# A transformer block with a routed feed-forward: token transposes moved from DMA to TensorE, expert weights gathered in two parts, loads reordered

## The chip, the cores and the metric

The program runs on all 8 cores of one Trainium2 chip. The metric is the device time of the slowest core in microseconds (us). Each core does half a sequence of one batch element, and no core talks to another, so the time of the program is that of whichever core loses most to waits.

## The reference

`x` has shape (4, 8192, 1024). With `xn = layernorm(x)` the program computes `x + s * silu(f)`:

```python
# s: linear attention and a dense feed-forward on xn
h = layer_norm(xn); q, k, v = split(h @ qkv_w.T)         # 16 heads of 64
q, k = elu(q) + 1, elu(k) + 1
kv = einsum('bhnd,bhne->bhde', k, v); ksum = k.sum(tokens)
attn = (q @ kv) / (q . ksum + 1e-6)
y1 = xn + attn @ proj_w.T + proj_b
s = y1 + gelu(layer_norm(y1) @ fc1_w.T + fc1_b) @ fc2_w.T + fc2_b
# f: mixture of experts on xn, 2 of 16 experts for a token
out = (silu(xn @ wg_s) * (xn @ wu_s)) @ wd_s             # 2 shared experts of 512
comb = top-2 of softmax(xn @ router_w), normalised
f = out + sum_e comb_e * (silu(xn @ wg_r[e]) * (xn @ wu_r[e])) @ wd_r[e]   # width 256
```

## The kernel before

A core owns 4096 tokens (32 tiles of 128) and also reads the other half of its sequence for the sums over keys and values. The program is one instruction stream for each engine, written out by hand. Marks (`count(...)`) and waits (`w.wait_ge(...)`) order the engines, and each engine works strictly in the order of its own stream, so an instruction that waits holds up all that is written behind it.

**Keys and values** (to about 600 us): for each of 64 tiles TensorE makes four products of 8 matmuls (L581) and accumulates `kv` (L603). During tiles 44 to 60 it also builds the list of which token sits in which slot of the routed work: for each of 64 columns (`slot_low`, L1791, on GpSimd, and `slot_high`, L1236, on VectorE) one-hot tiles `ohl` and `ohh` are made, and TensorE multiplies them (L691) a tile later. GpSimd makes both halves of `ohl` (L1797, L1799). At the end of this stage GpSimd makes the diagonal tile `dg` (`diag`, L1753) and loads the projection weights `wp` (L1830).

**Queries and projection** (to about 861 us): 76 steps. VectorE writes `y1`, ScalarE normalises it (`norm2`, L1616) into three rotating buffers `h2`, GpSimd makes the offset that `norm2` needs (`offset2`, L1772), and SyncE stores both to memory (L453, L456). `norm2` of a tile waits until the store of the tile three before has landed. GpSimd also loads the shared experts' weights; `wdsb` at step 60 (L1893). At step 67 it issues the gather of the tokens of routed tile 0, of the expert weights of routed tiles 0, 1 and 2, and of the tokens of tile 1 (L1875 to L1879); behind the loop follow the weights of tile 3 and the tokens of tiles 2 and on (L1897 to L1902). All DMAs that GpSimd issues go through one queue (q0 of the profile's page), those of SyncE through another (q1).

**Experts** (861 to 1543 us): RT = 79 routed tiles of 128 slots, each for one expert, and 96 units of the shared experts (`SHARED`, L159), each of 16 matmuls. The loop of TensorE for routed tile j is: gate and up of tile j (8 matmuls, L862), down of tile j-1 (4 matmuls, L881), turning the gathered tokens of tile j+1 (8 transposes, L850), one unit of the shared experts (L813 or L827), turning the routed hidden tile (2 transposes, L871), sometimes a second unit. Tiles are walked in four walks, each with its own weight buffer; the index of a gather points out of bounds where the expert stays the same, and then nothing is moved. One gather brings all 6144 columns of an expert (gate, up and down), is waited for by L862, and may only be issued when the down product that last used the buffer is done. From routed tile 55 on three walks are left, so the buffer comes free one tile later.

The shared experts read the own tokens transposed, 512 at a time (`xnt`, two buffers). These come from memory by DMA transposes that SyncE issues (`turn_x`, L438): groups 0 and 1 during the projection, groups 2 to 7 four transposes at a time from `after_unit` (L474), when the last gate unit that used the buffer is done. In the same SyncE stream stand the stores of the routed results `yr` (`store_y`, L460) and of the shared results `sh` (L472). ScalarE and VectorE write `yr` of tile j when the store of tile j-2 has landed (L1687, L1404). ScalarE's order for tile j is: silu of the routed gate, its half of `yr` of tile j-1, the copy of the turned tokens of tile j+1 (`xgt`, L1681), then the shared units.

ScalarE's first silu (L1665) waits for the last stores of `y1` and `h2`, because `sgs`, `sr`, `mr` and `xgt` lie in memory that those tiles used.

**Dense feed-forward** (1543 us to the end): 8 groups of 256 matmuls each for fc1 (L915) and fc2 (L933), and the final gate.

Of the kernel before, what the change touches and what calls it, by code (L numbers as in the profile page):

```python
# [192 lines left out]

def write_program(nc, count, stack, pb):
# [11 lines left out]
    wr = din("wr", [16 * 128, 6144])  # L206
# [134 lines left out]
    wrb += [Mem(nc, yreg + 48 * KB, yreg + 64 * KB).alloc("wrb2", [128, 6144], BF16)]  # L341
    xg = [Zc.alloc(f"xg{i}", [128, D], BF16) for i in range(4)]
    wrb += [Zc.alloc("wrb3", [128, 6144], BF16)]
# [4 lines left out]
    mrt = [Zc.alloc(f"mrt{i}", [128, 256], BF16) for i in range(2)]  # L348
    yr = [Zc.alloc(f"yr{i}", [128, D], BF16) for i in range(2)]
# [51 lines left out]
    def sync(e):  # L401
# [87 lines left out]

        for j in range(RT):  # L490
            if j >= 2:
                store_y(j - 2)
            for n in range(units_of(j - 1)[0] if j else 0, units_of(j)[0]):
                after_unit(SHARED[n])
# [45 lines left out]
    def tensor(t):  # L540
# [293 lines left out]

        def shared_unit(n):
            kind, g, q = SHARED[n]
            (gate_up if kind == "gu" else down)(n, g, q)

# [107 lines left out]
    def vector(v):  # L946
# [455 lines left out]
        def routed_out(j):  # L1402
            w.wait_ge("routed_down", j, 1)
            if j >= 2:  # L1404
                w.wait_ge("y_stored", j - 2)
            v.tensor_copy(yr[j % 2].ap()[:, 512:1024], pb[7][:, :]).then_inc(*count("dve", "y", j, 1))

        for n in range(FIRST_UNITS):
            shared_unit(n)
        for j in range(RT):  # L1410
# [7 lines left out]
            a, b = units_of(j)  # L1418
            shared_unit(a)
            w.wait_ge("mid_turned", j)  # L1420
            if j >= 2:
                w.wait_ge("routed_down", j - 2, 1)
            else:
                for k in range(4):
                    w.wait_ge("h2_stored", NO - 1 - k)
# [54 lines left out]
    def scalar(s):  # L1480
# [203 lines left out]
        def routed_out(j):  # L1684
            w.wait_ge("routed_down", j, 0)
            if j >= 2:
                w.wait_ge("y_stored", j - 2)  # L1687
            s.activation(yr[j % 2].ap()[:, 0:512], pb[6][:, :], AF.Copy).then_inc(
                *count("act", "y", j, 0))
# [41 lines left out]
    def gpsimd(g):  # L1731
# [59 lines left out]
        def slot_low(n):  # L1791

            i, low = n // 2, (4, 5)[n % 2]
            if n >= 8:
# [3 lines left out]
                            op1=ALU.mult).then_inc(*count("pool"))  # L1798
            g.tensor_scalar(ohl[n % 8].ap()[:, 128:256], iotab.ap(), a, c_of(C_PCOL),  # L1799
                            op0=ALU.is_equal, op1=ALU.mult).then_inc(*count("pool", "slot_low", n))  # L1800
# [9 lines left out]
        for t in range(4, NT):  # L1810
# [40 lines left out]
        def gather_weights(j):  # L1851
            if LAST_USE[j] is not None:
                w.wait_ge("routed_down", LAST_USE[j], 1)
            elif j == 0:
                w.wait_ge("fq", NG * 8 - 1)
            elif j == 3:
                w.wait_ge("y1_stored", NO - 4)
                w.wait_ge("h2", NO - 4)
            g.indirect_dma_start(  # L1859
                out=wrb[BUF[j]].ap(), out_offset=None, in_=wr,  # L1860
                in_offset=bass.IndirectOffsetOnAxis(ap=widx.ap()[:, TILE[j]:TILE[j] + 1], axis=0),
                bounds_check=last_weight, oob_is_err=False).then_inc(
                *count(f"wr_load{BUF[j]}", "wr", j, by=16))

        for s in range(NSTEP + 2):
# [25 lines left out]
            if s == 60:  # L1891
                w.wait_ge("y1", 47)
                g.dma_start(out=_t3(wdsb.ap(), D), in_=_rows(wds)).then_inc(  # L1893
                    *count("wd_load", "wd_loaded", by=16))
# [74 lines left out]
def _host_layout(inputs):  # L1969
# [6 lines left out]
    def rep(a):  # L1976
# [35 lines left out]
        wr=wr.reshape(16 * 128, 6144),  # L2012
# [34 lines left out]
```

## Time and profile before

| | us |
|---|---|
| median of 3 runs | 2445.44 (2442.46 to 2461.25) |
| the profiled execution's own time | 2441.35 |
| span of its slowest core (core 7) | 2439.8 |
| spans of all cores | 2387.8 to 2439.8 |

The span runs from a core's first to its last instruction. The profiled execution is 1.55 us longer than the span of its slowest core, and 4.09 us under the median.

### The profile page before, as it was taken

To read this page: it belongs to the slowest core of one execution; us is meant where nothing else is said; L and a number is where in the kernel's file an instruction comes from. 1 tells how busy PE (TensorE), PEld (TensorE's weight loads), DVE (VectorE), ACT (ScalarE), POOL (GpSimd) and SP (SyncE) were. 2 spreads that over 40 slices of the span, in tenths; PEclk is the share of its full clock that TensorE was granted. 3 is DMA by queue.
4 is the path that set the end of the run, shared out by engine and by line. 5 is a ranking of instruction groups with operands and counts; after the bars stand their busy time and mean duration, and the time that the engine had idled before them with its cause. 6 is when DMAs were issued, how large, how long until landed. Compare 5 with 4: busy or idle time off the path is not lost.

```text
span 2439.8 us, 33621 instructions; the slowest of 8 cores (2387.8 to 2439.8 us)
## 1 busy us (share of the span) xinstructions
PE 2249.9 (92%) x11607; PEld 1057.1 (43%) x11607; DVE 1055.7 (43%) x1729; ACT 836.2 (34%) x1357; POOL 634.4 (26%) x612
## 2 busy tenths in 40 slices
PE   4899999898799949919999999999999999999998
PEld 1355544444344424404444444444444444444443
DVE  4667778665898812202222222132415041322414
ACT  1343433333688723303333333313131222213130
POOL 2003322775444213202222222111202021111202
PEclk9999999999899979959999999999999999999999
DMA  8485554344487476996786764931413132231412
GB/s 211 116 177 132 141 109 92 82 96 70 74 137 157 123 158 140 132 78 143 170 164 151 169 131 118 203 107 53 138 45 128 35 121 69 87 104 52 129 44 86
DMA packets 189301, 284.99 MB, mean 117 GB/s; under 512 B 88080, under 2 KB 113040, under 8 KB 186832
## 3 DMA queue, kind: packets, MB, share of 16 engines
q0 software_dynamic: 59648, 118.54, 28.1%
q1 hardware_dynamic: 129488, 164.31, 23.5%
q8 instruction: 96, 1.57, 0.3%
q14 instruction: 69, 0.57, 0.1%
HBM read 467.84 MB, written 71.04 MB: 221 GB/s over the span
## 4 chain that ended last, share of the span: by engine, by line
PE 82%; DVE 4%; DMA 4%; SPq 4%; POOL 2%; issue 2%; ACT 1%; DVEq 0%; POOLq 0%; ACTq 0%
PE pb L915 18%; PE pb L933 18%; PE pb L581 14%; PE pb L813 8%; PE pb L862 5%; PE pb L725 4%; PE pb L827 4%; PE pb L769 4%; SPq L440 4%; PE pb L881 3%; PE pb L850 1%; DMA y_d<-y 1%; DMA wkf<-wkT 1%; PE pb L603 1%; POOL ohl L1799 1%
## 5 line engine op out<-in xcount | busy, mean ns | idle before, releaser
L915 PE MATMUL pb<-h2t,fc 128*128 128x512 bf16 x2048 | 445.0, 380 | 3.8 <-DVE h2t L1437 3.8
L933 PE MATMUL pb<-fc,ge 128*128 128x512 bf16 x2048 | 443.3, 379 | 0.0
L915 PEld LDWEIGHTS pb<-h2t,fc 128*128 128x128 bf16 x2048 | 200.8, 98 | 246.8 <-issue 6.4
L933 PEld LDWEIGHTS pb<-fc,ge 128*128 128x128 bf16 x2048 | 200.4, 98 | 241.6
L1717 ACT ACTIVATE ge<-pb,f1c 128x512 bf16<-128x512 f32 x256 | 176.0, 688 | 294.4 <-PE pb L915 294.4
L581 PE MATMUL pb<-wk,xt 128*128 128x512 bf16 x1024 | 236.4, 383 | 7.1 <-DVE kp L1018 4.9
L581 PE MATMUL pb<-wv,xt 128*128 128x512 bf16 x1024 | 235.1, 381 | 3.3 <-DVE wv L982 3.0
L1946 POOL TENSOR_TENSOR tt<-tt,y1d 128x1024 f32<-128x1024 f32 x32 | 67.9, 2121 | 521.1 <-DVE tt L1463 521.1
L1457 DVE SCALAR_TENSOR_TENSOR th<-th,acc 128x1024 f32<-128x1024 f32 x32 | 39.2, 1224 | 377.5 <-ACT th L1728 377.5
L1859 POOL DMA_INDIRECT wrb<-wr,widx x79 | 78.7, 997 | 442.0 <-PE pb L850 427.0
L1728 ACT ACTIVATE th<-acc 128x1024 f32<-128x1024 f32 x32 | 33.7, 1054 | 374.1 <-DVE acc L1449 374.1
L862 PE MATMUL pb<-wrb,xgt 128*128 128x512 bf16 x632 | 151.0, 382 | 2.3 <-DMA wrb<-wr,widx 2.3
L813 PE MATMUL pb<-xnt,wgsb 128*128 128x512 bf16 x512 | 122.4, 382 | 32.5 <-DVE mids L1392 32.5
L1505 ACT ACTIVATE ke<-kp,col 128x512 bf16<-128x512 f32 x128 | 91.9, 722 | 173.5 <-DVE kp L1018 173.4
L581 PEld LDWEIGHTS pb<-wk,xt 128*128 128x128 bf16 x1024 | 97.6, 98 | 123.6 <-issue 16.9
L1018 DVE SCALAR_TENSOR_TENSOR kp<-pb,ss,kb 128x512 f32<-128x512 f32 x128 | 95.2, 749 | 124.7 <-PE pb L581 121.3
L581 PEld LDWEIGHTS pb<-wv,xt 128*128 128x128 bf16 x1024 | 97.9, 98 | 113.4 <-issue 9.2
L1392 DVE TENSOR_TENSOR mids<-pb,sgs 128x512 bf16<-128x512 f32 x64 | 44.2, 692 | 231.9 <-PE pb L871 166.3
L1922 POOL DMA_INDIRECT r<-yr_d,slot x64 | 70.1, 1095 | 224.4 <-DVE acc L1449 200.3
L725 PE MATMUL pb<-xt,wq 128*128 128x512 bf16 x512 | 123.6, 386 | 1.0 <-ACT vb L1525 1.0
L769 PE MATMUL pb<-P,fq 128*128 128x512 bf16 x512 | 119.8, 379 | 2.3 <-DVE fq L1337 2.3
L813 PE MATMUL pb<-xnt,wusb 128*128 128x512 bf16 x512 | 120.9, 379 | 0.0
(192 smaller groups left out, 2773.7 us busy)
## 6 DMA issues: line engine op xcount, KB each, us to landing
xb<-x SPq DMA_DIRECT2D x64, 512.0 KB, 4.3
xt<-xT POOLq DMA_DIRECT2D x24, 1024.0 KB, 11.7
yr_d<-yr SPq DMA_DIRECT2D x79, 256.0 KB, 2.7
xo<-x SPq DMA_DIRECT2D x32, 512.0 KB, 3.4
out<-xo SPq DMA_DIRECT2D x32, 512.0 KB, 2.6
xn_d<-xn SPq DMA_DIRECT2D x32, 256.0 KB, 2.6
y_d<-y SPq DMA_DIRECT2D x32, 256.0 KB, 4.1
h_d<-h SPq DMA_DIRECT2D x32, 256.0 KB, 5.5
```

What stands on the lines that cost most here:

```text
L440: e.dma_start_transpose(out=_t3(xnt[g % 2].ap(), 512)[:, :, q * 128:(q + 1) * 128], in_=xn_d[t0:t0 + 128, :]).then_inc(*count(f"xnt_load{g ...
L581: last = t.matmul(bank[:, :], xt[g % 2].ap()[:, k * 512 + q * 128:k * 512 + q * 128 + 128], weights.ap()[:, k * D + h * 512:k * D + h * 51 ...
L725: last = t.matmul(pb[n % 3][:, :], wq.ap()[:, k * D + c * 128:k * D + c * 128 + 128], xt[g % 3].ap()[:, k * 512:(k + 1) * 512], start=k == ...
L769: last = t.matmul(pb[5 + m % 3][:, :], fq[g % 3].ap()[:, c * 512 + q * 128:c * 512 + q * 128 + 128], P.ap()[:, c * D + h * 512:c * D + h * ...
L813: last = t.matmul(pb[pair + b][:, :], weights.ap()[:, k * D + m * 128:k * D + m * 128 + 128], xnt[g % 2].ap()[:, k * 512:(k + 1) * 512], s ...
L827: last = t.matmul(pb[pair + h][:, :], mid_at(g, k)[:, q * 128:q * 128 + 128], wdsb.ap()[:, k * D + h * 512:k * D + h * 512 + 512], start=k ...
L862: last = t.matmul(pb[4][:, :], xgt[j % 2].ap()[:, c * 128:(c + 1) * 128], wrb[BUF[j]].ap()[:, c * 512:(c + 1) * 512], start=c == 0, stop=c ...
L915: last = t.matmul(pb[m % 4][:, :], fc1.ap()[:, c * HID + o * 128:c * HID + o * 128 + 128], h2t.ap()[:, c * 512:(c + 1) * 512], start=c == ...
L933: last = t.matmul(pb[4 + 2 * (i % 2) + h][:, :], ge.ap()[:, k * 512 + q * 128:k * 512 + q * 128 + 128], fc2.ap()[:, k * D + h * 512:k * D ...
L1018: v.scalar_tensor_tensor(kp[n % 3].ap(), pb[PLACE["k", t, h] % 5][:, :], s_of(t, 1), kb1.ap()[:, h * 512:(h + 1) * 512], op0=ALU.mult, op1 ...
L1505: s.activation(ke[n % 3].ap(), kp[n % 3].ap(), AF.Exp, bias=c_of(C_NEG1)).then_inc(*count("act", "exp_k", n))
L1717: s.activation(ge.ap()[:, o * 512:(o + 1) * 512], pb[o % 4][:, :], AF.Gelu, bias=f1c.ap()[:, o:o + 1]).then_inc(*count("act", "gelu", 32 * ...
```

## The change

Six things are changed together; the computation is the same.

- Groups 2 to 7 of `xnt` are turned on TensorE. SyncE loads 24 row tiles of 128 tokens (`load_rows`) into two buffers `xr`, TensorE turns each by 8 transposes into a free bank of the shared units (`turn_rows`), and VectorE copies the bank into `xnt` (`turned_rows`). One row tile is done every second routed tile, at the tiles in `ROWS_AT`. Groups 0 and 1 and the transposes of `h2` stay as they were.
- An expert's weights are two tensors in memory, `wgu` (4096 columns) and `wdn` (2048), and two gathers. The first waits only for the gate and up product that last used the buffer and is waited for by L862, the second waits for the down product and is waited for by L881. In GpSimd's loop the gather of the tokens of tile j+2 now stands ahead of the gathers of the weights of tile j.
- The gathers at the start are spaced: tokens and weights of tile 0 at step 67, those of tile 1 at step 71, the weights of tiles 2 and 3 behind the loop. The gather for tile 3 waits for the last four stores of `y1` and the last three of `h2`.
- The load of `wdsb` moves from step 60 to behind the gather for tile 3, ahead of the token gather of tile 2.
- Tiles are laid out anew: `sgs`, `sr`, `mr`, `xgt`, `mrt` no longer lie on `y1` and `h2`, so ScalarE's first silu and VectorE's first `mrt` lose their waits for stores; the fourth weight buffer and `yr` lie there, and the first `yr` waits.
- The second half of `ohl` is made by VectorE instead of GpSimd, and GpSimd issues the load of `wp` ahead of the second `diag`.

```diff
+ROWS_AT = {step_of(("gu", g - 2, 7)) + 1 + 2 * q: 4 * g + q for g in range(2, NG) for q in range(4)}
...
-            elif q == 7 and g + 2 < NG:
-                w.wait_ge("gu", g, 7)
-                w.wait_ge("xn_stored", (g + 2) // 2 * 8 + 7)
-                for p in range(4):
-                    turn_x(g + 2, p)
...
+        def load_rows(n):
+            if n >= 2:
+                w.wait_ge("rows_turned", n - 2)
...
+            i = ROWS[n]
+            e.dma_start(out=xr[n % 2].ap(), in_=xn_d[i * 128:(i + 1) * 128, :]).then_inc(
+                *count(f"xr_load{n % 2}", "rows", n, by=16))
...
+        def turn_rows(n, u):
+            wait_shared_read(w, u - 1)
+            w.wait_ge("rows", n)
+            bank = pb[2 * ((u + 1) % 2)].bitcast(BF16)
+            for c in range(8):
+                last = t.transpose(bank[:, c * 128:(c + 1) * 128], xr[n % 2].ap()[:, c * 128:(c + 1) * 128],
+                                   identb.ap())
...
         def routed_gate_up(j):
             w.wait_ge("xgt", j)
-            w.wait_ge("wr", j)
+            w.wait_ge("wgu", j)
...
         def routed_down(j):
             w.wait_ge("mrt", j)
+            w.wait_ge("wdn", j)
...
+            if j in ROWS_AT:
+                turn_rows(ROWS.index(ROWS_AT[j]), a)
             shared_unit(a)
...
+            v.tensor_scalar(ohl[n % 8].ap()[:, 128:256], iotab.ap(),
+                            small((S, E2)[n % 2])[:, i:i + 1], c_of(C_PCOL), op0=ALU.is_equal,
+                            op1=ALU.mult).then_inc(*count("dve"))
...
+        def turned_rows(n, u):
+            g, q = ROWS[n] // 4, ROWS[n] % 4
+            w.wait_ge("rows_turned", n)
+            w.wait_ge("gu", g - 2, 7)
+            v.tensor_copy(_t3(xnt[g % 2].ap(), 512)[:, :, q * 128:(q + 1) * 128],
+                          _t3(pb[2 * ((u + 1) % 2)].bitcast(BF16)[:, :], 128)).then_inc(
+                *count("dve", "rows_read", n))
...
-                    w.wait_ge("y1_stored", NO - 1)
-                    w.wait_ge("y1_stored", NO - 2)
-                    w.wait_ge("h2_stored", NO - 4)
                 s.activation(sgs[n % 2].ap(), pb[pair][:, :], AF.Silu).then_inc(
...
-                diag(1)
                 w.wait_ge("ids", 63)
                 g.dma_start(out=_t3(wp.ap(), D), in_=_rows(wpT)).then_inc(
                     *count("wp_load", "wp_loaded", by=16))
+                diag(1)
...
         def gather_weights(j):
             if LAST_USE[j] is not None:
-                w.wait_ge("routed_down", LAST_USE[j], 1)
+                w.wait_ge("routed", LAST_USE[j])
...
             elif j == 3:
-                w.wait_ge("y1_stored", NO - 4)
-                w.wait_ge("h2", NO - 4)
+                for k in range(4):
+                    w.wait_ge("y1_stored", NO - 1 - k)
+                for k in range(3):
+                    w.wait_ge("h2_stored", NO - 1 - k)
...
             if s == 67:
                 gather_tokens(0)
                 gather_weights(0)
+            if s == 71:
+                gather_tokens(1)
                 gather_weights(1)
-                gather_weights(2)
-                gather_tokens(1)
...
+        gather_weights(2)
         gather_weights(3)
+        w.wait_ge("y1", 47)
+        g.dma_start(out=_t3(wdsb.ap(), D), in_=_rows(wds)).then_inc(
+            *count("wd_load", "wd_loaded", by=16))
         for j in range(RT):
+            if j + 2 < RT:
+                gather_tokens(j + 2)
             if j >= 4:
                 gather_weights(j)
-            if j + 2 < RT:
-                gather_tokens(j + 2)
```

## Rows read from the trace of the kernel before

**Rows 1.** Spans and granted TensorE clock of the cores.
```profile
core 4: 2434.4 us, clock 0.970
...
core 6: 2405.6 us, clock 0.977
core 7: 2439.8 us, clock 0.972
```

**Rows 2.** Stages, core 7: length, busy PE, PEld, DVE, ACT, POOL; clock, DMA share, GB/s.
```profile
430.00:600.00 170.00, 153.34 (x897) 75.89 (x895) 94.67 (x204) 60.29 (x112) 123.21 (x155) 0.98 0.41 82
...
861.00:1543.00 682.00, 585.83 (x3278) 288.46 (x3277) 173.35 (x345) 219.32 (x339) 167.45 (x177) 0.93 0.74 142
```

**Rows 3.** Waits of TensorE, core 7: total us, times, longest.
```profile
PE pb L871 <- ACT xgt L1681: 57.6, 2, 55.4
PE pb L813 <- DVE mids L1392: 32.5, 1, 32.5
...
PE pb L691 <- POOL ohl L1799: 11.9, 9, 2.2
...
PE pb L862 <- DMA wrb<-wr,widx: 2.3, 1, 2.3
```

**Rows 4.** Waits of TensorE, core 4.
```profile
PE pb L813 <- DVE mids L1392: 36.2, 1, 36.2
...
PE pb L871 <- ACT xgt L1681: 21.1, 2, 18.4
PE pb L862 <- DMA wrb<-wr,widx: 19.1, 5, 5.1
```

**Rows 5.** Waits of TensorE, core 6.
```profile
PE pb L813 <- DVE mids L1392: 36.0, 1, 36.0
...
PE pb L862 <- DMA wrb<-wr,widx: 7.2, 3, 2.7
...
PE pb L871 <- ACT xgt L1681: 4.4, 1, 4.4
```

**Rows 6.** Timeline of SyncE, core 7, the stretch of the longest wait.
```profile
1011.47 71.63 SPq L440 DMA_TRANSPOSE xnt<-xn_d  x4
```

**Rows 7.** Timeline of TensorE, core 7, first routed tiles.
```profile
901.34 3.36 PE L813 MATMUL pb<-xnt,wgsb 128*128 128x512 bf16 x8 [32.48 <-DVE mids L1392]
904.54 1.89 PE L813 MATMUL pb<-xnt,wusb 128*128 128x512 bf16 x8
...
914.59 0.61 PE L850 MATMUL pb<-identb,xg 128*128 128x128 bf16 x8
...
921.20 0.61 PE L850 MATMUL pb<-identb,xg 128*128 128x128 bf16 x8
```

**Rows 8.** Groups of instructions by form, core 7.
```profile
L1681 ACT ACTIVATE xgt<-pb 128x1024 bf16<-128x1024 bf16 x79 | 80.9, 1024 | 17.7 <-PE pb L850 17.7
...
L1799 POOL TENSOR_SCALAR ohl<-iotab,rsm,col 128x128 bf16<-128x128 bf16 x64 | 52.6, 822 | 5.7
...
L1243 DVE TENSOR_SCALAR ohh<-row,rsm 128x80 bf16<-128x80 f32 x64 | 13.5, 277 | 0.1
...
L1301 DVE TENSOR_SCALAR kb<-blk,ksc 128x128 bf16<-128x128 f32 x8 | 10.7, 1410 | 0.0
```

**Rows 9.** Timeline of ScalarE, core 7, its first silu.
```profile
898.44 1.28 ACT L1665 ACT_TABLE_LOAD   x1 [12.53 <-DMA y_d<-y]
```

**Rows 10.** Landing of the first weight gather, issued at 849.65 (tile wrb).
```profile
DMA to landing us min/median/max: 12.9/12.9/12.9
```

**Rows 11.** Landing of the token gather issued at 853.47 (tile xg).
```profile
DMA to landing us min/median/max: 30.9/30.9/30.9
```

**Rows 12.** DMA issues: engine, times, KB of one, us to landing.
```profile
wdsb<-wds POOLq DMA_DIRECT2D x1, 2048.0 KB, 16.6
```

**Rows 13.** Timeline of GpSimd, core 7, start of the experts.
```profile
849.65 1.03 POOL L1859 DMA_INDIRECT wrb<-wr,widx  x1 [0.27 <-issue]
...
882.60 1.01 POOL L1845 DMA_INDIRECT xg<-xn_d,gidx  x1 [0.27 <-issue]
```

More of the change, by code:

```diff
@@ L191, in units_of, with step_of @@
     return FIRST_UNITS + n * j // RT, FIRST_UNITS + n * (j + 1) // RT
+def step_of(unit):
+    n = SHARED.index(unit)
+    return next(j for j in range(RT) if units_of(j)[0] <= n < units_of(j)[1])
+ROWS_AT = {step_of(("gu", g - 2, 7)) + 1 + 2 * q: 4 * g + q for g in range(2, NG) for q in range(4)}
+ROWS = sorted(ROWS_AT.values())
+assert all(step_of(("gu", g - 2, 7)) + 7 < step_of(("gu", g, 0)) for g in range(2, NG))
 def write_program(nc, count, stack, pb):
@@ L205, in write_program @@
     rw = din("rw", [D, 16])
-    wr = din("wr", [16 * 128, 6144])
+    wgu = din("wgu", [16 * 128, 4096]); wdn = din("wdn", [16 * 128, 2048])
     wgs = din("wgs", [D, D]); wus = din("wus", [D, D]); wds = din("wds", [D, D])
@@ L340, in write_program @@
     wrb = [Zc.alloc(f"wrb{i}", [128, 6144], BF16) for i in range(2)]
-    wrb += [Mem(nc, yreg + 48 * KB, yreg + 64 * KB).alloc("wrb2", [128, 6144], BF16)]
+    Yc = Mem(nc, yreg + 48 * KB, yreg + 64 * KB)
+    wrb += [Yc.alloc("wrb2", [128, 6144], BF16)]
+    xr = [Yc.alloc(f"xr{i}", [128, D], BF16) for i in range(2)]
     xg = [Zc.alloc(f"xg{i}", [128, D], BF16) for i in range(4)]
-    wrb += [Zc.alloc("wrb3", [128, 6144], BF16)]
     xgt = [Zc.alloc(f"xgt{i}", [128, D], BF16) for i in range(2)]
@@ L348, in write_program @@
     mrt = [Zc.alloc(f"mrt{i}", [128, 256], BF16) for i in range(2)]
+    wrb += [Zc.alloc("wrb3", [128, 6144], BF16)]
     yr = [Zc.alloc(f"yr{i}", [128, D], BF16) for i in range(2)]
@@ L488, in turn_h @@
                 *count("h2t_load", "h2t", g, by=16))
+        def load_rows(n):
+            if n >= 2:
+                w.wait_ge("rows_turned", n - 2)
+            elif n == 0:
+                w.wait_ge("q", NG * 8 - 1)
+                for k in range(4):
+                    w.wait_ge("xn_stored", 8 * k + 7)
+            i = ROWS[n]
+            e.dma_start(out=xr[n % 2].ap(), in_=xn_d[i * 128:(i + 1) * 128, :]).then_inc(
+                *count(f"xr_load{n % 2}", "rows", n, by=16))
+        load_rows(0)
+        load_rows(1)
         for j in range(RT):
@@ L492, in sync @@
                 store_y(j - 2)
+            if j >= 1 and j - 1 in ROWS_AT:
+                n = ROWS.index(ROWS_AT[j - 1]) + 2
+                if n < len(ROWS):
+                    load_rows(n)
             for n in range(units_of(j - 1)[0] if j else 0, units_of(j)[0]):
@@ L833, in down @@
                 count.same(("mid_free", g), ("shared", n, 1))
+        turned = {}
         def shared_unit(n):
             kind, g, q = SHARED[n]
+            if n % 2 in turned:
+                w.wait_ge("rows_read", turned.pop(n % 2))
             (gate_up if kind == "gu" else down)(n, g, q)
+        def turn_rows(n, u):
[5 more added lines that the diff above has]
+                                   identb.ap())
+            last.then_inc(*count("pe", "rows_turned", n))
+            turned[(u + 1) % 2] = n
         def turn_tokens(j):
@@ L1405, in routed_out @@
                 w.wait_ge("y_stored", j - 2)
+            else:
+                for k in range(3):
+                    w.wait_ge("h2_stored", NO - 1 - k)
             v.tensor_copy(yr[j % 2].ap()[:, 512:1024], pb[7][:, :]).then_inc(*count("dve", "y", j, 1))
+        def turned_rows(n, u):
[5 more added lines that the diff above has]
+                *count("dve", "rows_read", n))
+            if q == 3:
+                count.same(("xnt", g), ("rows_read", n))
         for n in range(FIRST_UNITS):
@@ L1418, in vector @@
             a, b = units_of(j)
+            if j in ROWS_AT:
+                turned_rows(ROWS.index(ROWS_AT[j]), a)
             shared_unit(a)
@@ L1422, in vector @@
                 w.wait_ge("routed_down", j - 2, 1)
-            else:
-                for k in range(4):
-                    w.wait_ge("h2_stored", NO - 1 - k)
             v.tensor_copy(mrt[j % 2].ap(), pb[5].bitcast(BF16)[:, 0:256]).then_inc(
@@ L1687, in routed_out @@
                 w.wait_ge("y_stored", j - 2)
+            else:
+                for k in range(3):
+                    w.wait_ge("h2_stored", NO - 1 - k)
             s.activation(yr[j % 2].ap()[:, 0:512], pb[6][:, :], AF.Copy).then_inc(
@@ L1797, in slot_low @@
             g.tensor_scalar(ohl[n % 8].ap()[:, 0:128], iotab.ap(), a, float(i), op0=ALU.is_equal,
-                            op1=ALU.mult).then_inc(*count("pool"))
-            g.tensor_scalar(ohl[n % 8].ap()[:, 128:256], iotab.ap(), a, c_of(C_PCOL),
-                            op0=ALU.is_equal, op1=ALU.mult).then_inc(*count("pool", "slot_low", n))
+                            op1=ALU.mult).then_inc(*count("pool", "slot_low", n))
         def add_bias(i):
@@ L1856, in gather_weights @@
             elif j == 3:
-                w.wait_ge("y1_stored", NO - 4)
-                w.wait_ge("h2", NO - 4)
+                for k in range(4):
+                    w.wait_ge("y1_stored", NO - 1 - k)
+                for k in range(3):
+                    w.wait_ge("h2_stored", NO - 1 - k)
             g.indirect_dma_start(
-                out=wrb[BUF[j]].ap(), out_offset=None, in_=wr,
+                out=wrb[BUF[j]].ap()[:, 0:4096], out_offset=None, in_=wgu,
                 in_offset=bass.IndirectOffsetOnAxis(ap=widx.ap()[:, TILE[j]:TILE[j] + 1], axis=0),
                 bounds_check=last_weight, oob_is_err=False).then_inc(
-                *count(f"wr_load{BUF[j]}", "wr", j, by=16))
+                *count(f"wgu_load{BUF[j]}", "wgu", j, by=16))
+            if LAST_USE[j] is not None:
+                w.wait_ge("routed_down", LAST_USE[j], 1)
+            g.indirect_dma_start(
+                out=wrb[BUF[j]].ap()[:, 4096:6144], out_offset=None, in_=wdn,
+                in_offset=bass.IndirectOffsetOnAxis(ap=widx.ap()[:, TILE[j]:TILE[j] + 1], axis=0),
+                bounds_check=last_weight, oob_is_err=False).then_inc(
+                *count(f"wdn_load{BUF[j]}", "wdn", j, by=16))
         for s in range(NSTEP + 2):
@@ L1890, in gpsimd @@
                     *count("wu_load", "wu_loaded", by=16))
[L1891 to L1894, printed above, removed]
+        gather_weights(2)
         gather_weights(3)
+        w.wait_ge("y1", 47)
+        g.dma_start(out=_t3(wdsb.ap(), D), in_=_rows(wds)).then_inc(
+            *count("wd_load", "wd_loaded", by=16))
         for j in range(RT):
+            if j + 2 < RT:
+                gather_tokens(j + 2)
             if j >= 4:
                 gather_weights(j)
-            if j + 2 < RT:
-                gather_tokens(j + 2)
             if j in FC1_AT:
@@ L2011, in _host_layout @@
         rw=np.ascontiguousarray(arr("L0_ffn_router_w")),
-        wr=wr.reshape(16 * 128, 6144),
+        wgu=np.ascontiguousarray(wr[:, :, 0:4096].reshape(16 * 128, 4096)),
+        wdn=np.ascontiguousarray(wr[:, :, 4096:6144].reshape(16 * 128, 2048)),
         wgs=np.ascontiguousarray(wg_s.transpose(1, 0, 2).reshape(1024, 1024)),
```

## The prediction

> **What bounds the kernel now.** I read first the spans of the cores: the slowest, core 7, takes 2439.8 us, core 4 2434.4, core 6 2405.6, at nearly one clock [rows 1]. With no talk between cores, the spread is waits, and each core has to be summed by itself. Then the busy time by stage: in the expert stage of core 7 TensorE works 586 of 682 us, in the stage of the slot lists 153 of 170; VectorE, ScalarE and GpSimd are far below [rows 2]. So TensorE with its waits sets the end, and the third view is TensorE's waits. Core 7 loses 57.6 us at L871, 32.5 at L813, 11.9 at L691 and 2.3 at L862 [rows 3]; core 4 36.2 at L813, 21.1 at L871, 19.1 at L862 [rows 4]; core 6 36.0, 4.4 and 7.2 [rows 5]. The reader should see three kinds: one start-up wait that all have, a big one that some cores have (L871), and small ones for weights.
>
> The big one is named ScalarE's `xgt`, but ScalarE had nothing to do. At 1011.47 SyncE begins four DMA transposes and is held by them for 71.63 us [rows 6]. Behind them in its stream stand the stores of `yr`; ScalarE cannot write the next `yr`, so it cannot copy `xgt`, so TensorE stops. Whichever core meets this worst is the slowest.
>
> **The change part by part.** The sum is made against the profiled execution (2441.35 us, which is 1.55 over core 7's span and 4.09 under the median).
>
> *Transposes on TensorE.* Removed: the 24 DMA transposes in the expert stage. I take all L871 waits as gone: 57.6, 21.1 and 4.4 us. Each long wait also drops the clock from 2.4 to 1.2 GHz: after 32.5 us of idleness 8 matmuls take 3.36 us where 8 take 1.89 [rows 7], 1.5 us more; I count that once per core. Added on TensorE: 24 times 8 transposes. A loop of one routed tile takes 921.20 - 914.59 = 6.61 us [rows 7] for 28 matmuls of 512 columns and 10 transposes of 128. At equal cost per column that is 6.61 / (28 + 2.5) = 0.217 us a matmul, 0.054 a transpose, 0.43 for eight; 24 times, on the path: +10.4 us. Bound above: the row's 0.61 for eight transposes [rows 7], 14.6. On VectorE 24 copies of 1024 columns out of PSUM, at most about ScalarE's 1.02 us for that shape [rows 8], 24.6 us together, hidden beside the unit that follows (VectorE is busy 173 of 682 us [rows 2]); uncovered they would cost that. Each copy must end before the unit after next, over 3 us later. The 24 row loads are plain and small and are asked for two row turns ahead, some 26 us; I cost them at nothing. SyncE issues 24 of them where it issued 24 transposes.
>
> Here a rule speaks against my reading. The Trainium skill, Advanced Engine Details and Errata, X-Bar Transpose (TRN2), says that transposing DMAs are as fast as plain ones. The trace of before disagrees for this mix: 71.63 us for four of 256 KB [rows 6]. By the rule the traffic around them would be to blame and the L871 waits would stay; that is the third case below.
>
> *Slot lists.* GpSimd makes 64 halves of `ohl` less, at 822 ns [rows 8]: 52.6 of its 123 busy us in this stage [rows 2]. Its list work per tile halves, and L691's 11.9 us [rows 3] go but for about 1 at the first tile. VectorE gets 64 more instructions; the nearest row is L1243, the other one-hot of the same columns, made in this stage beside GpSimd's lists: 277 ns [rows 8]. That is 18 us on an engine busy 95 of 170 [rows 2], hidden, since an accumulation waits for VectorE's features only two products later. Upper bound: 1410 ns, what L1301 of this size takes beside a two-input operation of GpSimd [rows 8]; that is 90 us, and the features would be late. The Trainium skill's SBUF — State Buffer, SBUF: two separate sides, calls the port that VectorE and GpSimd share a lock that one instruction holds whole while the other waits; by it the upper price would be paid here too, and the 10 us below would be a loss. I take 277, the row of this very stage. Putting `wp` first delays the second `diag` by one issue, 1 us. Gain 10 us on every core (bounds 2 and 12).
>
> *Start of the experts.* ScalarE's silu now waits until 898.44 for a store of `y1` [rows 9]. That wait is removed. What is late next is `norm2` of the last tile, which stays ahead of it in ScalarE's stream and needs an older store of `h2`; with two instead of three weight gathers ahead of that store I put it at about 870, so TensorE loses 5 us there instead of 32.5 (bounds 0 and 15).
>
> But one wait moves. GpSimd's queue is served in order: a token gather issued at 853.47 behind two weight gathers landed 30.9 us later, at 884.4 [rows 11]. In the new order the tokens of tile 2 are issued behind the gather for tile 3, which waits for all stores of `y1` and `h2`, and behind `wdsb`. The same three weight gathers as now stand ahead of those stores; their bytes are through at about 884 as now, and the stores with them (now the last ends at 898.44 [rows 9], since the gather for tile 3 goes ahead of it). From there: one weight gather, 12.9 us [rows 10]; `wdsb`, 16.6 us from issue to landing [rows 12], some 14 of it behind a busy queue; the tokens 1: about 912. TensorE needs them at the turn for tile 2, which without the old wait it reaches about 887 (870 + 5, then unit 2 and one and a half loops of 6.6). So TensorE waits about 25 us there, at L850, and the turn that now starts at 914.59 [rows 7] starts about 912. On core 7 this start gains some 2 us, on cores whose L813 wait is 36 us some 5. Lower bound of the new wait: 0, if the tokens are not held up; upper: 35, if the stores end at 894. The clock drops again, as it did.
>
> *Weights in two parts.* Each gather costs GpSimd 1.03 us and 0.27 of gap [rows 13], also where nothing moves. So 79 more of 1.3, in a loop that then has 3.9 of 6.6 us: hidden while it stays under 6.6. The first part is two thirds of the bytes; from tile 55 on it may be issued about one loop earlier. I take all but 2 us of L862 as gone: 17 on core 4, 5 on core 6, none on core 7 (bounds: nothing, and all). The token gathers, moved ahead, wait for a turn three loops back, no later than the old down wait; what queues behind them is the weights, by one issue.
>
> The sum: core 6: 2405.6 - 10 - 5 - 4.4 - 1.5 - 5 + 10.4 = 2390. Core 4: 2434.4 - 10 - 5 - 21.1 - 1.5 - 17 + 10.4 = 2390. Core 7: 2439.8 - 10 - 2 - 57.6 - 1.5 + 10.4 = 2379. The clock also falls less often after the many small waits (L691, L862), 1.5 us each time; I take 3 us off cores 4 and 6. Slowest 2387, plus 1.55: 2388 us, that is 53 under the profiled execution and 57 under the median.
>
> **The rivals.**
> *The tokens of tile 2 are not held up* (chance 0.20): the loads overlap better than in order, or the stores end early. Against it: rows 11. For it: the weights of tile 3 may be indexed out of bounds on some cores, and `wdsb` has to move only beside idle stores. Then the 25 us go too: 2363 (2354 to 2372).
> *The traffic was to blame, not the transposes* (0.07): stores of `yr` and row loads still queue between weight packets, and a wait like core 7's stays, 35 to 57 us on one core: 2388 + 46 = 2434 (2421 to 2445). For it: the stretch held weight and fc1 loads too. Against: SyncE was held by issuing the transposes themselves.
> *GpSimd becomes the bound* (0.04): three indirect DMAs in each loop. The loop is 6.6 us; if issuing costs x instead of 1.3, the 79 loops lose 79 (3x - 6.6). It decides at x = 2.2; at 2.6 it is 95 us, less what is gained: 2388 + 95 = 2483, slower. For it: the shared port and 79 more issues. Against: 1.03 us in each row I read [rows 13].
> *The forecast* (0.69): 2388, own range 2374 to 2404, from the bounds of the start wait and of L862.
>
> **How the numbers follow.** The time is that of the likeliest case. The range, 2356 to 2416, holds the forecast and most of the first rival; outside lie the third case, GpSimd's and the low end. About 1% is what a measurement of this kernel can tell from no change, so faster means below 2421. Forecast and first rival lie there, with 0.01 of the traffic's case: 0.90. Within 1%: 0.06, the rest of it. Slower: 0.04.
>
> **What would show it.** Right: no L871 wait over 3 us on any core; a wait of 15 to 35 us at L850 before the turn for tile 2, released by the token gather; L813's wait under 15 us; L691 under 2; `rows` turns of about 0.45 us of TensorE, without waits; L862 near 0 after tile 55; the spans of the cores within 25 us of each other. Wrong: SyncE still held for tens of us in the expert stage, GpSimd never waiting in the loop, VectorE's new one-hots over 1 us, or TensorE waiting for `rows_read`.

## The result and the profile after

The changed kernel takes 2419.09 us (median of 19 runs, 2405.16 to 2715.11) against 2444.07 us for the kernel before beside it (19 runs): a ratio of 0.990, with an interval of 0.987 to 0.993. It is faster, by 25 us where 57 were forecast, and lies outside the range. The profiled execution took 2449.38 us, more than the median: core 1, its slowest, took 2447.8 us in it and 2415.8 in the median. In some runs of either kernel a die or a pair of cores is held at a lower clock in stretches that nothing here touches; the spans, ratios and ranges below leave such runs out, while times are medians of all runs.

First the spans of the cores, which answer to [rows 1]:

```profile
core 0: 2374.9 us, clock 0.981
core 1: 2447.8 us, clock 0.969
...
core 3: 2414.6 us, clock 0.975
...
core 7: 2393.1 us, clock 0.981
```

Six cores lie between 2375 and 2393; cores 1 and 3 stand out, and neither is among the three that the prediction summed. Medians of the spans (28 runs of before beside the experiments, 14 of the changed kernel), beside the prediction's sum, with the 3 us that it takes off cores 4 and 6:

| core | before | forecast | after |
|---|---|---|---|
| 4 | 2424.4 | 2387 | 2392.6 |
| 6 | 2412.4 | 2387 | 2385.4 |
| 7 | 2415.3 | 2379 | 2381.9 |
| 1 | 2418.8 | none | 2415.8 |
| 3 | 2392.3 | none | 2400.2 |

So the three forecast cores came out within 6 us, and core 1, between cores 4 and 7 before, gained 3 us. What it waits for stands in TensorE's waits of core 1, total, times and longest, and beside it those of core 7, which answer to [rows 3]:

```profile
PE pb L913 <- ACT xgt L1738: 56.1, 1, 56.1
PE pb L892 <- DMA xg<-xn_d,gidx: 25.1, 1, 25.1
...
PE pb L840 <- DVE mids L1440: 12.1, 1, 12.1
...
PE pb L904 <- DMA wrb<-wgu,widx: 6.8, 2, 6.0
```

```profile
PE pb L892 <- DMA xg<-xn_d,gidx: 25.1, 1, 25.1
...
PE pb L840 <- DVE mids L1440: 9.3, 1, 9.3
...
PE pb L904 <- DMA wrb<-wgu,widx: 6.0, 5, 2.7
PE pb L726 <- POOL dg L1821: 5.4, 2, 2.7
```

(L913, L892, L904 and L840 after are L871, L850, L862 and L813 before.) The wait for the tokens of tile 2 is there as worked out, 25.1 us, and 24 to 30 on all eight cores. The wait at the first silu is 9.3 us on core 7 and 12.1 on core 1. But on core 1 a wait for `xgt` of 56.1 us is back, as long as core 7's 57.6 in [rows 3]; core 3 has one of 26.3. The chain of waits of core 1 around it, its longest pieces in order of time:

```profile
1388.20 3.47 PE pb L840 x16
1392.85 61.10 SPq L495
1454.11 15.15 DMA yr_d<-yr
1469.84 1.03 ACT xgt L1738
1471.37 3.41 PE pb L904 x8
```

This is [rows 6] once more: SyncE is held by a DMA transpose, behind it stand the stores of `yr`, then ScalarE's copy, then TensorE. L495 is `turn_h`: the one DMA transpose that the change left in the expert stage, 1 MB of `h2` for the first group of the dense feed-forward. GpSimd, which issues the gathers, stands as well, waiting for TensorE to be done with its next buffer (its timeline, core 1):

```profile
1391.05 0.99 POOL L1919 DMA_INDIRECT wrb<-wgu,widx  x1 [0.27 <-issue]
...
1414.31 0.99 POOL L1919 DMA_INDIRECT wrb<-wgu,widx  x1 [0.27 <-issue]
1476.99 0.99 POOL L1926 DMA_INDIRECT wrb<-wdn,widx  x1 [61.70 <-PE pb L892]
```

On other cores the same transfer is short: 4.8 to 10.2 us on cores 0, 2, 4, 5, 6 and 7. And it was short on core 1 in the kernel before, where it is L486. SyncE's timeline of before on core 1, and of after on core 2:

```profile
1418.24 4.94 SPq L486 DMA_TRANSPOSE h2t<-h_d  x1
```

```profile
1390.66 6.76 SPq L495 DMA_TRANSPOSE h2t<-h_d  x1
```

So the row of before gave no alarm: a transfer that cost nothing there costs 61 us after. The reader should see that on core 1 a gather of weights is issued at 1391.05, 1.8 us ahead of the transpose. (A gather stands there on every core, 0.8 us ahead on core 2; but where the expert stays the same it moves nothing.) The DMA view of the 61 us on core 1 (queue, packets, MB, share of 16 engines; the time to landing in the last line):

```profile
q1 hardware_dynamic: 3360, 0.86, 68.0%
q0 software_dynamic: 1287, 4.27, 57.2%
...
h2t<-h_d SPq DMA_TRANSPOSE x1, 75.8
```

The transpose goes in packets of 0.86 MB / 3360 = 256 bytes, beside 4.27 MB of gathers and of `fc1` in packets of 4.27 MB / 1287 = 3.3 KB on the mean. A packet of the transpose takes 0.680 x 16 x 61 us / 3360 = 198 ns.

The other parts in the rows of core 7: one turn of a row tile in TensorE's timeline, which moves the next unit by 1031.44 - 1031.00 = 0.44 us; the list products; VectorE's copies of the turns; and the two halves of `ohl` on VectorE and on GpSimd:

```profile
1031.00 0.61 PE L876 MATMUL pb<-identb,xr 128*128 128x128 bf16 x8
1031.44 3.62 PE L854 MATMUL pb<-wdsb,mids 128*128 128x512 bf16 x16
```

```profile
L718 PE MATMUL pb<-ohh,ohl 128*128 128x80 bf16 x128 | 7.4, 201 | 0.3 <-POOL ohl L1857 0.3
```

```profile
L1288 DVE TENSOR_SCALAR ohl<-iotab,rsm,col 128x128 bf16<-128x128 bf16 x64 | 20.8, 326 | 0.1
...
L1463 DVE COPY xnt<-pb 128x1024 bf16<-128x1024 bf16 x24 | 16.6, 691 | 3.1
```

```profile
L1857 POOL TENSOR_SCALAR ohl<-iotab,rsm 128x128 bf16<-128x128 bf16 x64 | 46.9, 735 | 46.6 <-PE pb L608 35.8 <-DVE fk L1072 6.7
```

### The profile page after: what moved, and what is told of

Its sections match the earlier page's. It is cut to its first block, busy times and chain, and to the rows that moved or that the text cites. A ratio compares the mean times of both kernels' runs of the same rounds, so it can differ in the third digit from the quotient of the medians.

```text
span 2447.8 us, 34236 instructions; the slowest of 8 cores (2374.9 to 2447.8 us)
## 1 busy us (share of the span) xinstructions
PE 2263.3 (92%) x11799; PEld 1069.2 (44%) x11799; DVE 1084.4 (44%) x1817; ACT 836.1 (34%) x1357; POOL 658.3 (27%) x627
## 4 chain that ended last, share of the span: by engine, by line
PE 84%; DMA 6%; DVE 4%; SPq 3%; issue 2%; ACT 1%; POOL 0%; DVEq 0%; POOLq 0%; ACTq 0%
PE pb L960 18%; PE pb L978 18%; PE pb L608 15%; PE pb L840 7%; PE pb L904 5%; PE pb L854 4%; PE pb L752 4%; PE pb L796 4%; PE pb L924 3%; SPq L495 2%; DMA wrb<-wgu,widx 1%; DMA h_d<-h 1%; PE pb L892 1%; PE pb L630 1%; DMA wkf<-wkT 1%
## 5 line engine op out<-in xcount | busy, mean ns | idle before, releaser
L904 PE MATMUL pb<-wrb,xgt 128*128 128x512 bf16 x632 | 152.7, 385 | 6.8 <-DMA wrb<-wgu,widx 6.8
L608 PEld LDWEIGHTS pb<-wv,xt 128*128 128x128 bf16 x1024 | 98.2, 98 | 115.5 <-issue 12.1
L1903 POOL DMA_INDIRECT xg<-xn_d,gidx x79 | 79.9, 1011 | 237.1 <-PE pb L892 142.2
L840 PE MATMUL pb<-xnt,wgsb 128*128 128x512 bf16 x512 | 124.0, 386 | 12.1 <-DVE mids L1440 12.1
L840 PE MATMUL pb<-xnt,wusb 128*128 128x512 bf16 x512 | 122.2, 382 | 0.0
```

The lines of the kernel that those rows point to most:

```text
L608: last = t.matmul(bank[:, :], xt[g % 2].ap()[:, k * 512 + q * 128:k * 512 + q * 128 + 128], weights.ap()[:, k * D + h * 512:k * D + h * 51 ...
L840: last = t.matmul(pb[pair + b][:, :], weights.ap()[:, k * D + m * 128:k * D + m * 128 + 128], xnt[g % 2].ap()[:, k * 512:(k + 1) * 512], s ...
L1903: g.indirect_dma_start(out=xg[j % 4].ap(), out_offset=None, in_=xn_d, in_offset=bass.IndirectOffsetOnAxis(ap=gidx.ap()[:, TILE[j]:TILE[j] ...
```

## The experiments

The theory formed from this: the transposes of `h2`, overlooked in the sum, hold SyncE where gathers are in flight, and it is the division of the weights that puts a gather there, since the first part is issued one routed tile earlier than the undivided one. The rival is the prediction's third case: it is the traffic, and any transfer in it would do the same. The second question is what the 25 us at L892 are made of.

| kernel | us, median | to the kernel before (interval) | median span of core 1 |
|---|---|---|---|
| changed kernel (19 runs) | 2419.09 | 0.990 (0.987 to 0.993) | 2415.8 |
| `h2` rows on TensorE | 2397.3 | 0.988 (0.985 to 0.991) | 2393.7 |
| plain DMA for `h2` | 2397.51 | 0.989 (0.986 to 0.992) | 2393.2 |
| first gather not earlier | 2404.09 | 0.980 (0.972 to 0.987) | 2390.2 |
| tokens of tiles 2, 3 first | 2416.7 | 0.992 (0.987 to 0.997) | 2412.6 |
| both edits | 2385.54 | 0.984 (0.981 to 0.986) | 2382.8 |
| token gathers to tile 5 first | 2385.97 | 0.973 (0.968 to 0.979) | 2382.6 |
| transposes alone, on before | 2439.53 | 0.991 (0.986 to 0.996) | 2417.1 |
| slot lists alone, on before | 2429.15 | 0.986 (0.978 to 0.993) | 2412.4 |
| `wdsb` at step 60 again | 2367.74 | 0.974 (0.971 to 0.976) | 2361.8 |
| changed kernel, again | 2429.72 | 0.993 (0.988 to 0.998) | 2416.8 |
| both edits, again | 2379.24 | 0.979 (0.976 to 0.981) | 2377.7 |

The kernel before scatters by some 30 us from run to run, so the ratios carry that; spans of a core agree better (core 1 of the changed kernel: 2415.8 and 2416.8 in two sets of runs), and verdicts are read from them. The last three rows were run on one chip. The first gather not earlier, the token gathers to tile 5 and the two parts alone ran on another, where core 1 of the kernel before took 2431.9 us (2417.5 and 2413.0 in the two other sets) and the changed kernel was not run; their spans are set beside the others only with that in mind, and the traces decide.

**`h2` rows on TensorE.** The rows of the first group of `h2` go the way of the other groups.

```diff
-ROWS_AT = {step_of(("gu", g - 2, 7)) + 1 + 2 * q: 4 * g + q for g in range(2, NG) for q in range(4)}
+ROWS_AT = {step_of(("gu", g - 2, 7)) + 1 + 2 * q: 4 * g + q for g in range(2, NG + 1) for q in range(4)}
...
-                turn_h(0)
...
+            src = xn_d if i < NO else h2_d
```

> The changed kernel with its last DMA transpose of the expert stage taken out: the first 512 rows of h2 go the way of groups 2 to 7 (four row loads, 8 TensorE transposes each, four VectorE copies), and the last two pieces of fc1 are loaded some ten routed tiles later, because xr lies there. Theory (that transpose, L495, holds SyncE on some cores, 61.1 us on core 1 and 31.5 on core 3, and the L913 waits of 56.1 and 26.3 us follow from it): L913 under 3 us on every core, the expert stage of all cores ends within 25 us of each other, slowest core 2385 to 2400, about 0.980 of the kernel before. Rival (traffic is to blame, whatever kind of transfer is in it): a wait of 20 us or more at L913 stays on cores 1 and 3 near 1440 to 1470, and the time stays at 0.99.

Core 1, still the slowest in most runs, took 2389 to 2398 us, as expected of the slowest core; core 3 came down from 2400.2 to 2383.8. SyncE's longest piece on core 3 between 1375 and 1415 is the load of a row tile, and its `xgt` wait is gone. The ratio was missed (0.988 for 0.980), since the kernel before ran at 2418 to 2448 beside it.

**Plain DMA for `h2`.** Same bytes, same place in SyncE's stream, and the loads of `fc1` where they were; the transposing of that group is left out.

```diff
-                turn_h(0)
+                e.dma_start(out=_t3(h2t.ap(), D), in_=_rows(h2_d[0:512, :])).then_inc(
+                    *count("h2t_load", "h2t", 0, by=16))
```

> The changed kernel with L495's first transfer (group 0 of h2, 1 MB) at the same place in SyncE's stream as a plain DMA; the transposing of that group is left out. Theory (transposing is what holds SyncE): the plain transfer holds SyncE under 3 us on every core, L913 waits under 3 us, time within 0.3% of the kernel whose rows go through TensorE, about 0.98. Rival (any 1 MB among the weight gathers holds it): SyncE held 20 us or more on cores 1 and 3, L913 waits as in the changed kernel, 0.99.

SyncE's timeline of core 1:

```profile
1387.94 0.00 SPq L492 DMA_DIRECT2D h2t<-h_d  x1
1390.37 6.92 SPq L477 DMA_DIRECT2D yr_d<-yr  x2
```

The plain transfer does not hold SyncE at all, although gathers were in flight as before. Core 1 waits 6.2 us for `xgt` instead of 56.1 (under 3 were expected): what the traffic alone does to the stores is no more than that, the rest is transposing. The time is that of the kernel with rows on TensorE. The third case of the prediction falls. The DMA view of core 1 from 1387.9 to 1400:

```profile
q0 software_dynamic: 402, 1.97, 79.4%
q1 hardware_dynamic: 325, 0.67, 16.9%
```

The Trainium skill, Advanced Engine Details and Errata, X-Bar Transpose (TRN2), has transposing DMAs as fast as plain ones; beside gathers this case says otherwise: SyncE's queue moved 0.67 MB in 12.1 us when the transfer was plain, and 0.86 MB in 61 us when it was the transpose. The other seven transposes of 1 MB of `h2` on core 1, in the dense feed-forward, held SyncE for about 4 us each.

**First gather not earlier.** Two gathers as in the change, but both wait for the down product.

```diff
-                w.wait_ge("routed", LAST_USE[j])
+                w.wait_ge("routed_down", LAST_USE[j], 1)
```

> The changed kernel, but the first gather (gate and up columns) waits for the down product that last used the buffer, as the second does and as the undivided gather did; two gathers as before. Theory (the lead of one routed tile that the division gives the first gather is what puts it on top of L495's transposes on cores 1 and 3): on core 1 the gather that is issued at 1391.05, 1.8 us ahead of the transposes, comes some 6.6 us later, the transposes are through in under 12 us on every core, L913 waits under 5 us; L904 waits grow again, to 5 to 20 us on cores 1, 4 and 6; slowest core 2388 to 2402, 0.982. Rival (fc1 pieces and second parts are enough traffic, the lead does not matter): SyncE held 25 us or more by L495 on core 1, time 0.99 or above.

SyncE's timeline of core 1 and its DMA view from 1385 to 1395:

```profile
1385.81 8.17 SPq L495 DMA_TRANSPOSE h2t<-h_d  x1
```

```profile
q1 hardware_dynamic: 3715, 0.95, 72.1%
q0 software_dynamic: 233, 0.26, 22.1%
...
h2t<-h_d SPq DMA_TRANSPOSE x1, 13.1
```

The same transpose at the same place lands in 13.1 us instead of 75.8, with 0.26 MB beside it in these 10 us; a packet takes 0.721 x 16 x 10 / 3715 = 31 ns. The hold is 8.17 us on core 1 and 7.1 on core 3 (13.1 at most, on core 4), and no wait for `xgt` over 3 us is left. So in this kernel it is the lead of the first gather that made the hold. It escapes narrowly, though: the next gather of this core is issued at 1395.64, 1.7 us after the transposes let SyncE go. L904's waits for weights are 11.1, 13.1 and 6.9 us on cores 1, 4 and 6, against 6.8, 11.5 and 4.5 in the changed kernel. That difference, 2 to 4 us in one execution of each, is what the earlier issue gains in these waits; the hold cost core 1 some 22, by the two kernels above. (The spans of cores 4 and 7 are 8 us above the changed kernel's, on another chip; whether the lead is worth more there is not shown.)

Bytes beside a transpose are not enough for a long hold, though. On core 4 of the changed kernel L495 held SyncE for 10.24 us and landed after 14.2, with this beside it from 1389.74 to 1404:

```profile
q1 hardware_dynamic: 4420, 1.58, 54.0%
q0 software_dynamic: 1098, 1.30, 47.4%
```

The Trainium skill, DMA: Bandwidth & Descriptors, Queues, rings and completion order, says that a DMA engine goes round the queues it has work for, one packet from each in turn. The two packet times above, 31 ns with little in the other queue and 198 ns with gathers in it, would fit that; a third does not. On core 1 of the changed kernel from 1452 to 1464 the other queue is nearly empty:

```profile
q1 hardware_dynamic: 533, 0.14, 143.3%
q0 software_dynamic: 34, 0.16, 6.0%
```

A packet takes 1.433 x 16 x 12 / 533 = 516 ns there. So taking turns with big packets does not account for the slow ones; what does is not shown.

**Tokens of tiles 2 and 3 first**, right behind those of tile 1.

```diff
                 gather_tokens(1)
+                gather_tokens(2)
+                gather_tokens(3)
                 gather_weights(1)
...
-            if j + 2 < RT:
+            if 4 <= j + 2 < RT:
```

> The changed kernel with the token gathers of tiles 2 and 3 issued at step 71, right behind that of tile 1, ahead of three weight gathers and wdsb. Theory (the 24 to 30 us at L892 are the queue order alone): L892 under 3 us on all cores. But the weights of tile 3 still wait for the last stores, so a new wait of 5 to 15 us at L904 for them takes part of its place: net 10 to 20 us per core, and core 1 keeps its L913 wait; about 0.983 of the kernel before. Rival (the wait only changes its name): L904 for tile 3 or the first unit that reads wdsb waits 20 to 30 us, net under 5 us, 0.989.

TensorE's waits of core 7:

```profile
PE pb L892 <- DMA xg<-xn_d,gidx: 13.3, 1, 13.3
...
PE pb L904 <- DMA wrb<-wgu,widx: 6.6, 4, 2.2
```

The wait for tile 2 is gone, and half of it is back as a wait for the tokens of tile 4, which are now the first behind `wdsb` in the queue; the weights of tile 3, expected to be late, cost 2.2 us. Net it is 12 to 14 us (core 5: 2382.8 to 2368.9, core 7: 2381.9 to 2370.1). Core 1 keeps a hold (28.86 us in the profiled execution, where it waits 18.4 us at L913), so the time of the program hardly moves.

**Both edits**, and again on the last chip.

> The two edits together: no DMA transpose in the expert stage, and token gathers of tiles 2 and 3 ahead of the weights. If the two waits are separate causes the gains add: no L913 and no L892 wait over 3 us, slowest core 2368 to 2385, 0.973 to 0.978 of the kernel before. If one only covered the other: no better than the better of the two alone, about 0.980.

> The kernel with both edits again (no DMA transpose in the expert stage, token gathers of tiles 2 and 3 at step 71), on the same chip as the changed kernel: 2380 to 2388 us, 25 to 35 us under the changed kernel, of which some 20 by the transposes and some 10 by the token gathers.

The two sets of runs have medians of 2384.3 and 2379.2 us and lie between 2379 and 2386: the gains add. On one chip that is 40 us under the changed kernel (2419.3), where 25 to 35 were expected. Two expectations were missed: the ratios are 0.984 and 0.979, and a wait of 7.5 to 16.6 us for tokens is left at the turn (first profile, all cores).

**Token gathers to tile 5 first**, ahead of the weights of tile 3 and of `wdsb`; then the same **with `wdsb` back at step 60**.

```diff
         gather_weights(2)
+        gather_tokens(4)
+        gather_tokens(5)
         gather_weights(3)
```

```diff
-        w.wait_ge("y1", 47)
-        g.dma_start(out=_t3(wdsb.ap(), D), in_=_rows(wds)).then_inc(
...
+            if s == 60:
+                w.wait_ge("y1", 47)
+                g.dma_start(out=_t3(wdsb.ap(), D), in_=_rows(wds)).then_inc(
```

> The kernel with both edits (no DMA transpose in the expert stage, token gathers of tiles 2 and 3 at step 71), and the token gathers of tiles 4 and 5 now ahead of the weight gather for tile 3 and of wdsb. Theory (the 8 to 17 us that are left at the turn of tokens are tile 4's, queued behind wdsb): that wait falls under 3 us, and a smaller one, 0 to 8 us, appears at the first down unit of the shared experts, for wdsb; 6 to 14 us faster than the kernel with both edits, slowest core 2368 to 2378, 0.971 to 0.977 of the kernel before. Rival (the transfers are simply too many for that stretch, whatever their order): the wait moves to wdsb or to the weights of tile 3 in full, time within 3 us of the kernel with both edits.

> The kernel with six token gathers ahead, and the load of wdsb put back to step 60, where the kernel before had it; that undoes this one part of the change. In the kernel with wdsb late, TensorE waits 11 to 16 us at the gate and up of tile 4 for weights that are queued behind wdsb's 2 MB (on core 7 12.24 us, ended at 906.75). Theory (the bytes that are moved from 850 to 905 set the start, and wdsb's 2 MB are the part that need not be there): that wait falls under 5 us on most cores, slowest core 2365 to 2378, 6 to 12 us under the kernel with wdsb late. Rival (wdsb at step 60 delays the first weight gathers or the last stores by as much): waits of 8 us or more move to the first silu, to tile 0 or tile 3, and the time stays within 3 us.

TensorE's timeline of core 7, first with `wdsb` late, then with it at step 60 (idle time before a row in brackets):

```profile
894.24 0.28 PE L914 MATMUL pb<-identb,mr 128*128 128x128 bf16 x2
906.75 3.48 PE L905 MATMUL pb<-wrb,xgt 128*128 128x512 bf16 x8 [12.24 <-DMA wrb<-wgu,widx]
```

```profile
890.74 1.89 PE L905 MATMUL pb<-wrb,xgt 128*128 128x512 bf16 x8 [1.72 <-DMA wrb<-wgu,widx]
```

With six token gathers ahead the wait only moves to whatever is queued behind `wdsb` next, now the weights of tile 4, and the time is that of both edits: here the rival held. With `wdsb` loaded at step 60 the wait is gone on core 7, and the kernel takes 2367.74 us (five runs, 2364 to 2370): on the same chip 52 us under the changed kernel and 11.5 under both edits. Beside the six token gathers it is 18 us faster, but on another chip, and to the kernel before on each chip the two stand alike (0.973 and 0.974), so that size is not shown. By the wait, then, the place of `wdsb` that the change chose is a loss with the gathers in this order: its 2 MB do better at step 60, ahead of the gathers. In the changed kernel's own order that was not tried.

**The changed kernel, again.**

> The changed kernel itself once more, for a comparison on one chip: 2405 to 2425 us, slowest core core 1 or 3, with L495 holding SyncE 20 us or more on it, 0.985 to 0.992 of the kernel before. If its time here is below 2400, the gains of the kernels without that transpose were the chip's.

It took 2407 to 2434 us in four of its five runs, core 1 waiting 45.3 us at L913 behind a hold of 55.65 us. So the hold came back in a second set of runs.

**Two parts alone, put into the kernel before.** The transposes of groups 2 to 7 on TensorE alone (`load_rows`, `turn_rows`, `turned_rows` as in the change), and the slot lists alone (VectorE's half of `ohl`, `wp` ahead of the second `diag`).

> The kernel before, with groups 2 to 7 of xnt turned on TensorE and nothing else of the change. Theory: 24 times 0.43 us, 10.4 us, more work on every core, and the long waits for xgt of cores 7, 4 and 1 gone: core 7 some 2392, core 4 2422, the cores that had no such wait 8 to 12 us longer than before, 0.990 to 0.996 of the kernel before. Rival (VectorE's copies or the row loads are on the path): the cores without such a wait get 20 us or more longer, and the ratio is 1.0 or above.

The median span of core 7 falls from 2415.3 to 2400.1 and of core 4 from 2424.4 to 2402.6 (2392 and 2422 were expected); cores 3 and 5, which had no long wait, rise from 2392.3 to 2400.2 and from 2390.7 to 2406.2, that is 8 and 15.5 us for the 10.4 forecast. That is against all runs of the kernel before; against those on the same chip core 5 rises by 14.8 us, and core 3, whose spans lie between 2388.9 and 2425.1 there, falls by 1.6. So the spans do not size the turns. In the profiled execution 13 us of core 5's stand ahead of the experts (its first shared unit starts at 874.4, before at 861.1), where no row is turned. The 0.44 us in TensorE's timeline above is the better measure: 24 times that is 10.6 us. No `xgt` wait over 3.1 us is left on any core; L495, which is in this kernel too, held SyncE 9.5 us at most.

> The kernel before, with the second half of ohl made by VectorE and wp issued ahead of the second diag, and nothing else of the change. Theory: the waits for slot lists go, the projection starts 10 to 19 us earlier on every core, and the whole time falls by that: 0.992 to 0.996. Rival (the earlier start is eaten by the start of the experts or by the transposes, which set the end of cores 4 and 7 in any case): projection earlier, time within 0.3% of the kernel before.

Cores 3 and 5 fall from 2392.3 to 2375.8 and from 2390.7 to 2375.6, 16.5 and 15 us (26 and 15.8 against the kernel before on the same chip). In this kernel's stage on core 7 TensorE is busy for 158.60 us where it was for 153.34 [rows 2], and waits 0.3 us at L691. From the first to the last list product (L691) it takes 115.6 us where it took 131.6; on the eight cores that stretch is 16 to 21 us shorter. The idle time before L691 in the kernel before was not 11.9 but 25.3 us: for 13.4 us of it, in 12 pieces, the profile names no releaser. Here 0.7 is left.

## Why the prediction missed

**The failed step.** "Removed: the 24 DMA transposes in the expert stage. I take all L871 waits as gone: 57.6, 21.1 and 4.4 us." The waits of those 24 did go. But a 25th DMA transpose, of `h2`, stands in the same stage and in the same stream; the prediction did not list the transposes that stay, nor ask what the division of the weights would move next to them. So the wait that was taken as gone is there: 56.1 us on core 1 and 26.3 on core 3, behind holds of 61.10 and 31.54 us, which is also the prediction's own sign of being wrong, "SyncE still held for tens of us". With that transpose taken out, in either of two ways, the time is some 2397 us, inside the forecast's own range of 2374 to 2404. Its hold on core 1 is worth 2415.8 - 2393.5 = 22 us of the 31 that were missed; the other 9 were not traced.

**The sum was over three cores.** "Slowest 2387" is the largest of cores 4, 6 and 7. Those came out at 2393, 2385 and 2382, but core 1, at 2418.0 in the same view of before, was not summed. Summing it would not have found the miss: by the same rules, with its waits of 24.6 us at L871 and 4.5 at L862 and a start that gains some 4, it gives 2418.0 - 10 - 4 - 24.6 - 1.5 - 2.5 + 10.4 = 2386, since its row of the `h2` transpose in the trace of before was short (4.94 us).

**The division as gain only.** "I take all but 2 us of L862 as gone." On core 4, 11.5 us of 19.1 [rows 4] are left, on core 7 6.0 stand where 2.3 were, and the experiment without the lead shows that it gains 2 to 4 us in these waits on the cores that wait. It was costed as something that can only help. It does two things, though: a gather comes earlier for its product, and earlier into whatever else is on the DMA engines at that time.

**Right, with sizes.** The wait for tile 2's tokens: 25 forecast, 25.1 on core 7; and its reason, the order of one queue, since it moves from tile 2 to tile 4 and then to tile 4's weights as gathers are moved ahead, and goes when `wdsb` does. The start: 5 us forecast (0 to 15), 9.3 on core 7 and 12.1 on core 1. The row turns: 0.43 us each forecast, 0.44 in the timeline, VectorE's copy 691 ns under the bound of 1024. The slot lists: 10 us forecast; the wait of 11.9 fell to 0.3, the second `diag` costs 2 us (5.4 for 3.4), and the list stretch is 16 us shorter on core 7, more than the upper bound of 12, because idle time for which the profile names no releaser went as well. VectorE's half of `ohl` takes 326 ns beside GpSimd's 735, far from the 1410 of the upper bound.

That core 7 came within 3 us of its sum is in part luck: its lists gave some 4 us more than forecast (16 less the 2 of `diag`, for 10), and its start and its weights took them back (9.3 and 25.1 us of waits in place of 32.5, where 2 us of gain were forecast, and 6.0 in place of 2.3).

**The rivals.** "Tokens not held up" fell on every core (24.0 to 30.1 us). "The traffic was to blame" is nearer in time (2434) than the forecast, and has the right symptom, one long wait for `xgt` on one core; it is still not what happened: a plain transfer of the same size among the same gathers held SyncE for no time that shows. GpSimd did not become the bound: it waits 2.5 to 3.5 us for TensorE in most loops.

## What to carry to other kernels

When a costly kind of operation is taken out, list those of the kind that stay, and price them in the neighbourhood that the rest of the change makes for them, not in the one that the trace of before shows. An earlier issue is no free gain: name what is in flight at the new time. And a queue that is served in order was cured here by moving the bytes that were not needed yet out of it; moving the urgent ones forward one by one mostly handed the wait to the next.

## What was unexpected of the hardware

A DMA transpose of 1 MB went in 256-byte packets. These took 31 ns each with little beside them and 198 ns beside gathers, so that it landed after 13.1 us in one case and 75.8 in the other; for most of that time the engine that issued it was held (8.17 and 61.10 us). A plain transfer of the same 1 MB held its engine for no time that shows. Gathers beside it go with the slow packets on cores 1 and 3, but are not the whole of it: on core 4 the transpose landed after 14.2 us with 1.30 MB beside it, and on core 1 packets still took 516 ns when the gather queue was nearly empty. What makes them slow stays open.
